# Low halves in the second layer: from two engines to VectorE alone

## The diff under test

GpSimd makes none of the low halves any more. VectorE makes `kvw_lo` and the low half of pair 0 before product 3, those of pairs 1, 2 and 3 before products 4, 5 and 6, and those of pairs 4 to 7 at the end of the turn, after the result of the down matmuls (L1819) and `x3_lo` (L1823).

```diff
--- before.py
+++ after.py
@@ -1255,7 +1255,7 @@
         + [("inv", n) for n in range(8)] + [("x3t", 0)])
 RING_BANKS = 4
 QN_SLOTS = 4
-LOW_BEFORE = {4: 1, 6: 3}
+LOW_BEFORE = {3: 0, 4: 1, 5: 2, 6: 3}
 
 
 def layer1(nc, mem, dram, y_sorted, out):
@@ -1807,6 +1807,10 @@
                 experts_tile(b, 4)
                 if exists(b):
                     for j in range(PAIRS):
+                        if j == 3:
+                            wait(dve, s_kvh, b, 1, 1, NB)
+                            wait(dve, s_ao, b, 8, 0, 8 * NB)
+                            dve.tensor_tensor(kvw_lo[:], kvw[:], kvw_hi[:].bitcast(F32), ALU.subtract).then_inc(s_kvl, 1)
                         if j in LOW_BEFORE:
                             low_half(dve, b, LOW_BEFORE[j])
                         wait(dve, s_bc, b, 8, j + 1, 8 * NB)
@@ -1823,7 +1827,7 @@
                     dve.tensor_tensor(x3_lo[:], ps[:, ring_bank("x3t", 0), :], x3_hi[:].bitcast(F32),
                                       ALU.subtract).then_inc(s_x3l, 1)
                 if exists(b):
-                    for j in range(1, PAIRS, 2):
+                    for j in range(PAIRS):
                         if j not in LOW_BEFORE.values():
                             low_half(dve, b, j)
 
@@ -1879,13 +1883,6 @@
                     x_n = x_res[:, ds(nxt * NT, NT), :]
                     pool.tensor_tensor(x_n, x_n, b_o[:].unsqueeze(1).broadcast_to([P, NT, D]),
                                        ALU.add).then_inc(s_bo, 1)
-                if exists(b):
-
-                    wait(pool, s_kvh, b, 1, 1, NB)
-                    wait(pool, s_ao, b, 8, 0, 8 * NB)
-                    pool.tensor_tensor(kvw_lo[:], kvw[:], kvw_hi[:].bitcast(F32), ALU.subtract).then_inc(s_kvl, 1)
-                    for j in range(0, PAIRS, 2):
-                        low_half(pool, b, j)
 
             pool.wait_ge(s_set, 4)
             pool.wait_ge(s_wb, 16)
```

## What the kernel has to compute

```python
phi_q = relu(einsum('bhnd,hdr->bhnr', q, RF))
phi_k = relu(einsum('bhnd,hdr->bhnr', k, RF))
kv = einsum('bhnr,bhnd->bhrd', phi_k, v)
out = einsum('bhnr,bhrd->bhnd', phi_q, kv)
normalizer = einsum('bhnr,bhr->bhn', phi_q, phi_k.sum(axis=2))[..., None] + 1e-6
out = (out / normalizer).transpose(0, 2, 1, 3).reshape(b, n, 1024) @ W_out + b_out
```

## Where the time went without the edit

| what | value |
|---|---|
| median of 3 runs | 1976.91 us (1975.56 to 1982.92) |
| profiled execution | 1979.82 us, span 1978.1 us |
| PE busy, whole span | 1817.0 us (92%) |
| DVE busy | 1411.4 us (71%) |
| ACT busy | 969.5 us (49%) |
| POOL busy | 561.5 us (28%) |
| `qn_lo` on POOL (L1391) | 64 times, mean 1478 ns |
| `qn_lo` on DVE (L1391) | 64 times, mean 1090 ns |
| 1604 to 1900 us: PE, DVE, ACT, POOL busy | 287.18, 194.44, 162.82, 94.00 us of 296 |

### One profiled run, no edit

The page is one execution under the profiler, slowest core; times in us unless marked ns, Lnnn a source line. Parts: engine busy times, 40 slices in busy tenths (PEclk is TensorE's granted clock), DMA queues, the critical chain, the costliest instruction groups (busy, mean ns, idle before and its releaser), DMA issues. The chain is left out here.

```text
span 1978.1 us, 41925 instructions
## 1 busy us (share of the span) xinstructions
PE 1817.0 (92%) x11984; PEld 1338.4 (68%) x11985; DVE 1411.4 (71%) x3467; ACT 969.5 (49%) x1823; POOL 561.5 (28%) x632
## 2 busy tenths in 40 slices
PE   3999999999999999959999959999999999999996
PEld 2565565565566666558888847777777777777775
DVE  6888888888888888569655536666666666666664
ACT  1555555555555555523333335555555555555552
POOL 2222222222222222226300023333333333333311
PEclk8999999999999999979999979999999999999997
DMA  2562221112222222215422210000000000000000
GB/s 86 157 202 60 60 58 58 58 58 62 64 64 64 64 64 73 73 47 188 143 74 74 64 56 6 12 11 11 11 11 11 11 11 11 11 11 11 11 6 11
DMA packets 106335, 105.52 MB, mean 53 GB/s; under 512 B 13576, under 2 KB 76424, under 8 KB 106024
## 3 DMA queue, kind: packets, MB, share of 16 engines
q1 hardware_dynamic: 102184, 96.44, 16.4%
q0 software_dynamic: 4096, 8.40, 1.3%
HBM read 58.58 MB, written 46.14 MB: 53 GB/s over the span
## 5 line engine op out<-in xcount | busy, mean ns | idle before, releaser
L523 ACT ACTIVATE probs<-ps_b 128x512 f32<-128x512 f32 (+1 forms) x704 | 363.9, 561 | 345.5 <-PE ps_b L336 337.5
L639 DVE TENSOR_REDUCE neg_part<-ps_a 128x4 f32<-128x512 f32 x640 | 407.8, 685 | 29.3 <-PE ps_a L315 27.6
L315 PE MATMUL ps_a<-k_z,q_pk 128*128 128x512 f32 x640 | 314.2, 494 | 10.4 <-DVE neg_part L639 10.4
L778 POOL TENSOR_SCALAR_AFFINE_SELECT probs<-probs 128x512 f32<-128x512 f32 x256 | 163.7, 639 | 562.4 <-ACT probs L523 562.4
L336 PE MATMUL ps_b<-q_max,k_z 128*128 128x512 f32 (+3 forms) x1024 | 286.4, 335 | 6.5 <-ACT probs L523 5.9
L336 PEld LDWEIGHTS ps_b<-q_max,k_z 128*128 128x128 f32 x1024 | 182.2, 189 | 71.6 <-ACT probs L523 52.2
L352 PE MATMUL ps_o<-probs,v_pk 128*32 128x512 f32 (+3 forms) x2048 | 190.9, 445 | 0.0
L315 PEld LDWEIGHTS ps_a<-k_z,q_pk 128*128 128x128 f32 x640 | 123.0, 192 | 52.2 <-DVE neg_part L639 33.8
L1507 PE MATMUL ps<-xn,phi_k 128*128 128x130 f32 x1024 | 118.5, 276 | 0.0
L1701 DVE TENSOR_TENSOR h<-ps,silu 128x512 f32<-128x512 f32 x80 | 55.3, 692 | 85.4 <-ACT silu L1594 78.8
L1507 PEld LDWEIGHTS ps<-xn,phi_k 128*128 128x128 f32 x1024 | 116.0, 191 | 0.1
(11 more groups left out here) (287 smaller groups left out, 3872.8 us busy)
## 6 DMA issues: line engine op xcount, KB each, us to landing
k_z<-k_scratch SPq DMA_DIRECT2D x256, 48.0 KB
q_pk<-q_scratch SPq DMA_DIRECT2D x256, 48.0 KB
k_scratch<-kq_hi SPq DMA_DIRECT2D x32, 256.0 KB, 2.9
q_scratch<-kq_hi SPq DMA_DIRECT2D x32, 256.0 KB, 3.1
x_sorted<-zeros SPq DMA_DIRECT2D x12, 512.0 KB, 5.0
x_in<-x_sorted SPq DMA_DIRECT2D x24, 256.0 KB, 2.8
y_sorted<-y_go SPq DMA_DIRECT2D x24, 256.0 KB, 2.3
k_scratch<-kq_lo SPq DMA_DIRECT2D x16, 256.0 KB, 2.9
```

The source lines that it names most:

```text
L315: pe.matmul(bank, q_pk[:, ga, s * P:(s + 1) * P], k_z[:, ga, :, kb * P:(kb + 1) * P], start=kb > s, stop=True, skip_group_check=True).then ...
L523: act.activation(probs[:, s % 2, h0:h0 + heads, 0:n], ps_b[score_bank(B_BANKS, UNITS, g, u)][:, 0:heads * n].rearrange("p (h c) -> p h c", ...
L639: dve.tensor_reduce(neg_part[:, ga % 2, s, :, kb], ps_a[score_bank(A_BANKS, BLOCKS, ga, k)][:].rearrange("p (h c) -> p h c", h=GH), AX.X, ...
L778: pool.affine_select(out=diag, in_=diag, compare_op=ALU.is_ge, fill=0.0, base=0, pattern=[[0, GH], [-1, P]], channel_multiplier=1).then_in ...
```

## Timing with the edit

The kernel now needs 0.56% more time.

| | before | after |
|---|---|---|
| median of 5 runs | 1976.91 us (1975.56 to 1982.92) | 1990.64 us (1984.54 to 1993.15) |
| profiled execution, span | 1979.82 us, 1978.1 us | 1990.64 us, 1988.9 us |
| TensorE / VectorE / GpSimd busy | 1817.0 / 1411.4 / 561.5 us | 1816.9 / 1437.1 / 423.1 us |

The ratio after to before is 1.0056 (of the means; the medians lie 13.7 us apart), 95% interval 1.0036 to 1.0075: slower by 7 to 15 us. TensorE does the same work in both; GpSimd lost 138 us of work, VectorE gained only 26 us.

A forecast was written before the change was run, and what follows sets the result against it. TensorE was taken as the limit; 0.95 us at product 3 plus 0.5 us at low half 4 less 0.45 us gained made 1.0 us per turn, 16 us in 16 turns: 1993 us, range 1984 to 2001 us.

The forecast's parts named there:

- TensorE is the limit and waits only for products of the other engines: In the second layer TensorE runs almost without a gap; its few gaps sit at waits for VectorE or GpSimd products.
- The last of the spread matmuls, which had 0.8 us of slack, waits about 0.95 us for product 3: At the turn's end, two low halves ahead of product 3 delay it to near 1536.4 us; TensorE waits about 0.95 us.
- Low half 4 adds 0.5 us: At the output matmuls, low half 4 ends near 1542.6 us but is wanted near 1542.1 us: about 0.5 us more.
- Without the waits for GpSimd 0.45 us per turn is gained: At the output matmuls, two waits per turn for GpSimd's low halves vanish, some 0.2 us each: 0.45 us gained.
- Sum: 0.95 + 0.5 - 0.45 = 1.0 us per turn, 16 us in all: Over the loop's 16 turns, both added waits less the gain make each turn 1.0 us longer, 16 us in all.
- VectorE's low halves get quicker once GpSimd makes none: VectorE's 512-wide low halves of q drop from a median of 1.10 us to about 0.67 us.
- The 1024-wide low half takes VectorE 1.2 us: The weights' low half, moved from GpSimd ahead of product 3, was estimated at 1.2 us on VectorE.
- the wait at product 3 hidden and only the gain left: Strongest contrary case: products keep pace, only 0.45 us per turn gained, time 1970 us; chance of faster 0.06.

## Review

### Why the prediction was right, and which terms were off

The kernel went from 1976.91 to 1990.64 us (ratio 1.0056, 1.0036 to 1.0075). (Product j below is VectorE's multiplication of pair j's `phi_q` by the spread inverse norm; low half j is what the output matmuls of pair j need of it besides the high half.) **The cause is the weights' low half, a 1.22 us operation, put into VectorE's row of operations that TensorE waits for at the end of each turn.** With that operation alone back on GpSimd, and all of q's low halves still on VectorE, the kernel took 1971.57 us, faster than the kernel before, which took 1979.85 us beside it (ratio 0.9956), and a turn 48.87 us instead of 50.01 us. What counts is how late that row reaches low half 4, for which the output matmuls of pair 4 wait: they began 11.82 us after the turn's first spread matmul instead of 10.86 us before the change, 0.96 us later, and about 0.33 us came back because no second wait for GpSimd was left, which gives the 0.63 us by which a turn grew. With the weights' low half still on VectorE, but low halves 4 to 7 put ahead of `x3_lo` and of the addition of the down result, pair 4 began after 10.62 us and the kernel took 1972.68 us.

- *TensorE is the limit and waits only for products of the other engines.* Right: its busy time stayed at 1817 us, and the differences between the turns that were compared are differences in such waits.
- *The last of the spread matmuls, which had 0.8 us of slack, waits about 0.95 us for product 3.* Right: the output matmuls came 0.98 us later after the first spread matmul (8.75 us against 7.77 us). With both low halves put behind product 3, though, this wait vanished and the turn stayed at 50.03 us (1988.16 us): TensorE waited instead at pair 4, which began 11.81 us after the first spread matmul in place of 11.82 us. The prediction named both places and carried the delay of product 3 on to low half 4, so its sum holds; but this wait is no cost by itself. Both are places in one row of operations, and what counts is when low half 4 is ready.
- *Low half 4 adds 0.5 us.* Too large: pair 3 took 0.91 us to the start of pair 4 where 0.69 us is usual, a wait of 0.22 us. The estimate gave each of ten VectorE operations 0.62 us. They start 0.60 us apart when they follow without a wait, so product 3's end and low half 4's end lie 5.99 us apart (1543.02 to 1549.01 us) instead of 6.2 us.
- *Without the waits for GpSimd 0.45 us per turn is gained.* Too small: the waits alone were 0.46 us (0.25 us and 0.21 us over the usual 0.69 us), but the pair after a wait is slower too, 0.80 us and 0.81 us to the next start, about 0.11 us each, which the estimate left out. Two waits cost 0.69 us, and the one that remains after the change 0.34 us.
- *Sum: 0.95 + 0.5 - 0.45 = 1.0 us per turn, 16 us in all.* The traces give 0.98 + 0.34 - 0.69 = 0.63 us per turn, 10 us in 16 turns. The sum was thus 1.6 times too large, from two errors in the same direction. That the forecast of 1993 us came within 2.4 us of the measured median is in part luck: the two medians lie 13.7 us apart and the means 11.1 us, and the five runs of a kernel spread over 7 to 9 us.
- *VectorE's low halves get quicker once GpSimd makes none.* Right: 0.69 us each instead of a median of 1.10 us. With the weights' low half moved to VectorE while GpSimd kept half of q's, that operation took 2.13 us instead of 1.22 us and the kernel 2005.12 us (ratio 1.0132). The Trainium skill, page "SBUF — State Buffer", section "Who interferes with whom", says that a VectorE instruction with two SBUF inputs contends with a GpSimd instruction that reads SBUF, and one with at most one SBUF input, outside the two-port modes, does not. The trace agrees: in the kernel before, four products with one input in PSUM took 2.48 us, the usual 0.6 us each, though GpSimd's `kvw_lo` and then its low half ran beside most of them, while low halves with both inputs in SBUF slowed to a median of 1.10 us.
- *The 1024-wide low half takes VectorE 1.2 us.* Right: 1.22 us. The Trainium skill, page "VectorE: DVE Perf Modes", section on the TRN2 errata, gives (N + 151) / 0.96 ns for an fp32 `tensor_tensor`, measured there at 512 and 2048 elements. An estimate from this formula for 1024 elements is 1224 ns. The trace agrees: its median is 1215 ns.

As the way to a faster time the prediction named the wait at product 3 hidden and only the gain left, 1970 us. Read as hiding that wait alone, this did not come true: with the wait hidden by putting both low halves behind product 3, the kernel took 1988.16 us. A time near 1970 us came only where low half 4 was ready earlier too: 1971.57 us with the weights' low half on GpSimd and 1972.68 us with low halves 4 to 7 ahead of two operations that nobody yet waited for, with the same operations on VectorE as in the change.

### What to carry to other kernels

Follow the row of operations on the helper engine up to the last product that the limiting engine asks for; a wait that shows earlier in that row may only be its first sign, and moving work behind it gains nothing unless work also leaves the row ahead of the last product. A 2.4 us operation on a slow engine that nobody waits for is cheaper than 1.2 us on a fast engine whose next result is awaited. Where subtractions of two SBUF tensors would run on VectorE and GpSimd at the same time, give them to one engine or set them apart in time: here all of q's low halves on VectorE, with the weights' one on GpSimd before they begin, was the better split.

### What the runs showed that was not expected

- Operations with both inputs in SBUF that overlap on VectorE and GpSimd slow down, and in the turn looked at closely it was the later one each time. With only the weights' low half moved, GpSimd's first 512-wide low half began at 1643.09 us and took 1.28 us, as it does undisturbed. VectorE's 1024-wide one began beside it at 1643.32 us and took 2.13 us instead of 1.22 us. GpSimd's second began beside that and took 2.25 us.
- Moving the weights' low half alone, with GpSimd keeping half of q's, cost twice what the whole change did: 1.28 us a turn against 0.62 us.
- A wait of TensorE cost more than its length: a pair of heads whose output matmuls followed a wait took about 0.80 us instead of 0.69 us to the start of the next pair, even behind a wait of 0.05 us (1640.12 to 1640.93 us in the kernel with the weights' low half on GpSimd).
